# Masked heads summed by accumulating DMAs into two accumulators instead of by GpSimd additions

### What is the reference?

```python
q = xn @ wq.T                                  # 8 heads, two halves of 64
sim = einsum('pbnhd,hkpd->pbnhk', q, keys)     # 32 keys for each half
sx, ix = top_k(sim[0], 16); sy, iy = top_k(sim[1], 16)
scores, pk = top_k(sx + sy, 16)                # 16 best of all pairs, for each head
h = einsum('bnd,bnhkd->bnhk', xn, table_down[indices])
h = gelu(h) * softmax(scores)
out = einsum('bnhk,bnhkd->bnd', h, table_up[indices])

x = x + 0.5 * ffn(layernorm(x))
x = x + attention(layernorm(x))
x = x + 0.5 * ffn(layernorm(x))
```

### Which lines change?

`p_acc` gets a second accumulator for each of its two buffers: head 0 is masked straight into the even one, head 1 into the odd one. `w_buf` becomes a ring of four buffers. For heads 2 to 7 GpSimd no longer adds; it issues a DMA that adds the ring buffer to the accumulator of the head's parity, after the mask and after the DMA before it on the same accumulator has landed. `weigh` adds the two accumulators into `g_buf` and then multiplies by the gelu outputs: two GpSimd operations of 128x1024 where there was one. It is moved from unit 7 to unit 0 of the next step. The sixteen-fold counts are those of a DMA's semaphore.

```diff
+CHAINS = 2
+RING = 4
+CHAINED = HEADS // CHAINS - 1
...
-        w_buf = sb("w_buf", [P, 2, EXPERTS])
-        p_acc = sb("p_acc", [P, 2, EXPERTS])
+        w_ring = sb("w_ring", [P, RING, EXPERTS])
+        p_acc = sb("p_acc", [P, 2, CHAINS, EXPERTS])
...
+        def ring_slot(n, h):
+            return ((HEADS - CHAINS) * n.odd() + h - CHAINS) % RING
...
             def add_head(n, h):
 
-                added = n * (UNITS - 1) + (h - 1)
+                link = n * CHAINED + (h // CHAINS - 1)
+                added = (even_head_added, odd_head_added)[h % 2]
                 reach(pool, mask_done, n * UNITS + h + 1)
-                reach(pool, head_added, added)
-                nc.gpsimd.tensor_tensor(p_acc[:, n.odd(), :], p_acc[:, n.odd(), :],
-                                        w_buf[:, added.odd(), :], ALU.add).then_inc(head_added, 1)
+                reach(pool, added, link * 16)
+                pool.sem_inc(link_free, 1)
+                pool.dma_start(out=p_acc[:, n.odd(), h % 2, :], in_=w_ring[:, ring_slot(n, h), :],
+                               accum_op=ALU.add).then_inc(added, 16)
 
             def weigh(n):
 
-                reach(pool, head_added, (n + 1) * (UNITS - 1))
+                reach(pool, even_head_added, (n + 1) * (CHAINED * 16))
+                reach(pool, odd_head_added, (n + 1) * (CHAINED * 16))
+                reach(pool, gT_mm, n * 2)
+                nc.gpsimd.tensor_tensor(g_buf[:, :], p_acc[:, n.odd(), 0, :], p_acc[:, n.odd(), 1, :],
+                                        ALU.add).then_inc(chains_added, 1)
                 reach(pool, gelu_done, n + 1)
-                reach(pool, gT_mm, n * 2)
-                nc.gpsimd.tensor_tensor(g_buf[:, :], p_acc[:, n.odd(), :], act_h[:, n.odd(), :],
+                reach(pool, chains_added, n + 1)
+                nc.gpsimd.tensor_tensor(g_buf[:, :], g_buf[:, :], act_h[:, n.odd(), :],
                                         ALU.mult).then_inc(g_ready, 1)
 
             def one_round(j):
...
-                    if u > 0 and main:
+                    if u >= CHAINS and main:
                         add_head(main, u)
                     if u == 0 and ahead1:
                         parts(ahead1)
+                    if u == 0 and behind:
+                        weigh(behind)
                     if u == 1 and ahead2:
                         z_scale(ahead2)
-                    if u == 7 and main:
-                        weigh(main)
...
                 g = n * UNITS + h
                 reach(dve, exp_done, g + 1)
-                if h == 0:
-                    reach(dve, g_ready, n - 1)
-                    dst = p_acc[:, n.odd(), :]
+                if h < CHAINS:
+                    if h == 0:
+                        reach(dve, g_ready, n - 1)
+                    dst = p_acc[:, n.odd(), h, :]
                 else:
-                    added = n * (UNITS - 1) + (h - 1)
-                    reach(dve, head_added, added - 1)
-                    dst = w_buf[:, added.odd(), :]
+                    link = n * CHAINED + (h // CHAINS - 1)
+                    reach(dve, (even_head_added, odd_head_added)[h % 2], (link - 1) * 16)
+                    dst = w_ring[:, ring_slot(n, h), :]
```

More of the change, by code:

```diff
@@ L251, in build @@
         mask_done = sem("mask_done")
-        head_added = sem("head_added")
+        even_head_added = sem("even_head_added")
+        odd_head_added = sem("odd_head_added")
+        chains_added = sem("chains_added")
+        link_free = sem("link_free")
         g_ready = sem("g_ready")
```

### Where does the old version spend its time?

One profiled execution on the slowest core, in us unless ns is written; L12 is line 12 of the kernel. 1 busy time (PEld: TensorE's weight loads), 2 busy tenths in 40 slices (PEclk: granted clock), 3 DMA queues, 4 the chain that ended last, 5 costly groups with the idle time before them and its releaser, 6 DMA issues.

```text
span 2738.5 us, 36455 instructions
## 1 busy us (share of the span) xinstructions
PE 2036.4 (74%) x8373; PEld 1153.2 (42%) x8514; DVE 2501.6 (91%) x10040; ACT 1626.9 (59%) x3349; POOL 1572.9 (57%) x918
## 2 busy tenths in 40 slices
PE   5676767777777777877777777787877777786755
PEld 2353434444444444434434444443434444344432
DVE  7966999999999999999999999999999999997775
ACT  3554655656666665656666665565656666574544
POOL 3733565665655656565665656566565665655255
PEclk8888989889889887989898898888989898898876
DMA  3000000000000000000000000000000000000000
GB/s 141 1 1 1 1 1 3 1 3 0 1 2 0 2 0 2 0 0 2 0 3 0 3 0 1 2 0 3 0 1 2 0 2 0 2 1 0 3 2 2
DMA packets 5671, 13.17 MB, mean 5 GB/s; under 512 B 1040, under 2 KB 4240, under 8 KB 4816
## 3 DMA queue, kind: packets, MB, share of 16 engines
q1 hardware_dynamic: 5520, 11.75, 1.2%
HBM read 9.65 MB, written 2.10 MB: 4 GB/s over the span
## 4 chain that ended last, share of the span: by engine, by line
DVE 61%; PE 19%; ACT 9%; issue 9%; POOL 1%; DVEq 0%; DMA 0%; POOLq 0%; SPq 0%; ACTq 0%
DVE w_buf L956 13%; DVE a_att L997 7%; DVE x_all L1010 6%; DVE rest L890 4%; DVE neg_max L985 3%; ACT e_buf L642 3%; DVE cands_a L915 3%; DVE top L894 2%; DVE cands_b L922 2%; PE s_ps L450 2%; DVE top L887 2%; DVE mix L993 2%; PE att_m L520 2%; PE s_ps L446 2%; PE att_m L544 2%
## 5 line engine op out<-in xcount | busy, mean ns | idle before, releaser
L813 POOL TENSOR_TENSOR p_acc<-p_acc,w_buf 128x1024 f32<-128x1024 f32 x448 | 1067.0, 2382 | 713.2 <-DVE w_buf L956 712.5
L642 ACT ACTIVATE e_buf<-s_ps,bias 128x1024 f32<-128x1024 f32 x512 | 572.7, 1119 | 313.1 <-PE s_ps L450 285.1
L956 DVE SCALAR_TENSOR_TENSOR w_buf<-s_ps,thr,e_buf 128x1024 f32<-128x1024 f32 x448 | 571.0, 1275 | 28.2 <-ACT e_buf L642 26.9
L446 PE MATMUL s_ps<-select_sb,high_midT 128*128 128x512 bf16 x883 | 313.1, 426 | 159.0 <-DVE w_buf L956 113.6
L450 PE MATMUL s_ps<-select_sb,lowT 64*128 64x512 bf16 x1024 | 343.4, 419 | 0.5 <-issue 0.4
L997 DVE SCALAR_TENSOR_TENSOR a_att<-e_att,mix 128x256 f32<-128x256 f32 x256 | 297.1, 1200 | 4.5
L781 POOL TENSOR_TENSOR out_scale<-mean_sq,minus_half 128x2 f32<-128x2 f32 x128 | 90.1, 704 | 342.3 <-DVE mean_sq L1003 342.1
L528 PE MATMUL att_s<-xlT,t_sb 128*128 128x256 f32 x1024 | 277.9, 419 | 6.9 <-ACT t_sb L694 4.0
L1010 DVE SCALAR_TENSOR_TENSOR x_all<-r_sb,out_scale,x_all 128x128 f32 (+1 forms) x256 | 255.2, 1037 | 4.1 <-POOL out_scale L781 2.3
L699 ACT ACTIVATE e_att<-att_s,neg_max 128x256 f32<-128x256 f32 x512 | 235.2, 478 | 33.3 <-DVE neg_max L985 33.3
L537 PE MATMUL att_m<-ident_sb,a_att 128*128 128x128 f32 x512 | 99.4, 326 | 185.7 <-DVE a_att L997 127.6
(11 more groups left out here) (100 smaller groups left out, 4102.9 us busy)
## 6 DMA issues: line engine op xcount, KB each, us to landing
out<-x_all SPq DMA_DIRECT2D x16, 128.0 KB, 1.8
x_all<-x SPq DMA_DIRECT2D x1, 1792.0 KB, 20.1
wqa_sb<-wq_a SPq DMA_DIRECT2D x1, 1024.0 KB, 7.7
wka_sb<-wk_a SPq DMA_DIRECT2D x1, 1024.0 KB, 9.7
wva_sb<-wv_a SPq DMA_DIRECT2D x1, 1024.0 KB, 11.7
woT_sb<-woT SPq DMA_DIRECT2D x1, 1024.0 KB, 13.7
wn_sb<-wvT SPq DMA_DIRECT2D x1, 1024.0 KB, 15.9
wq_sb<-wq SPq DMA_DIRECT2D x1, 512.0 KB, 4.8
```

The costliest lines, as they stand in the source:

```text
L446: mm(s_ps[:, h % 2, half], high_midT[:, n.odd(), h, :], select_sb[:, half], start=True, stop=False)
L642: go(e_buf[:, h % 2, :], s_ps[:, h % 2, :], ACT.Exp, bias=bias[:, n.odd(), h:h + 1]).then_inc(exp_done, 1)
L813: nc.gpsimd.tensor_tensor(p_acc[:, n.odd(), :], p_acc[:, n.odd(), :], w_buf[:, added.odd(), :], ALU.add).then_inc(head_added, 1)
L956: v.scalar_tensor_tensor(dst, s_ps[:, h % 2, :], thr[:, n.odd(), h:h + 1], e_buf[:, h % 2, :], ALU.is_ge, ALU.mult).then_inc(mask_done, 1)
```

### How long did it take before?

| what | value |
|---|---|
| median of 3 runs | 2732.40 us (2731.06, 2732.40, 2736.49) |
| span of the profiled execution | 2738.5 us |
| VectorE (DVE) busy | 2501.6 us, 91% |
| TensorE (PE) busy | 2036.4 us, 74% |
| ScalarE (ACT) busy | 1626.9 us, 59% |
| GpSimd (POOL) busy | 1572.9 us, 57% |
| share of the chain of waits | DVE 61%, PE 19%, ACT 9%, issue 9%, POOL 1% |
| DMA, share of 16 engines' time | 1.2% for the one queue that the kernel issues on |

### What happened to the run time?

Change in run time: -12.7%.

The changed kernel takes 2391.06 us (median of 4 runs, 2385.52 to 2392.54), where the kernel before took 2734.44 us beside it (4 runs, 2731.06 to 2737.97). The ratio is 0.8734, with a 95% interval of 0.8718 to 0.8750: 343 us less.

What follows compares the result with a forecast made beforehand. The prediction took VectorE as the limit, held by GpSimd's additions: 389 us of holding less a fifth leaves 310 us, smaller operations' gains being set against new limits. It predicted 2420 us, range 2290 to 2640 us.

Steps and rivals of the forecast that it cites:

- VectorE is the limit, and GpSimd's additions cost through it: VectorE, busy 91% of the span: its two-SBUF-input operations are held until GpSimd tensor operations end; 389 us held in all.
- The sum: VectorE's attention mix 183 us, attention update 177, two-element mix at least 29: 389 us, less a fifth, leaves 310.
- TensorE and a late `g_buf`: TensorE, 2036 us busy, becomes a second limit and `g_buf`'s product waits for the last DMA; set against smaller operations' gains, unsized.
- The DMAs stay hidden: Accumulating 512 KB DMAs land in perhaps 7 us; a chain has two units per link, about 9.4 us after the change.
- The strongest rival: GpSimd's in-order waits: a 12 us link makes steps about 45 us, 64 taking 2880 us; slower by over 0.2%: 0.13.

### Why was the prediction right?

The prediction was 2420 us in a range of 2290 to 2640, and 2391.06 us were measured. The changed kernel is faster because the sums over the heads are no longer GpSimd tensor operations (but for one in seven), which had held up VectorE's own instructions. VectorE's busy time fell from 2501.6 to 2009.9 us for the same instructions, while its idle time grew by 143.5 us.

**VectorE is the limit, and GpSimd's additions cost through it.** Right. The prediction read this from durations: the attention mix had a median of 485 ns but a mean of 1200, the attention update 344 against 1037, and the longest ones lasted as long as one addition of 2382 ns. After, the medians are 482 and 344 ns and the means 596 and 401. Three runs show the cause. With GpSimd's additions put back into the new layout the kernel took 2722.3 us, ratio 1.0003 to before (0.9980 to 1.0025), so two accumulators, four buffers and a later product bring nothing by themselves. With additions of constants that nobody waits for, put beside the DMAs, it took 2640.9 us, 250 more than the changed kernel. With memsets in the same place, of 2.25 us each, it took only 2444.7 us, although GpSimd was then busy for 75% of the span: 88 pairs of the attention mix and 87 of the attention update ran beside a memset, none of them held. So VectorE's operations with two SBUF inputs were held by GpSimd operations that read SBUF, and not by those that only write. The masks, which have one input in PSUM, never took over 1287 ns in the kernel before.

The prediction named the operations with two SBUF inputs alone, and that is too narrow. An operation with one tensor in SBUF as its input can be held as well: the attention's normalization (`xl`) took 1.17 us instead of 0.34 beside a GpSimd tensor operation of 1.2 us, 14 times of 32, before and after the change alike. And the memsets held the small scaling of the thresholds all 61 times that they met it, 172 ns alone and up to 2507 ns beside one; that group grew from 11.8 to 52.2 us, more than any other of VectorE's in the kernel with the memsets.

The Trainium skill says the same in "SBUF — State Buffer", § SBUF: two separate sides: VectorE and GpSimd share a pair of ports that is locked for a whole instruction, and a VectorE operation with two SBUF inputs meets that lock only against a GpSimd operation that reads SBUF, while one in a two-port mode meets it against any. The trace agrees on the first: 2.85 us for a pair of the attention mix beside an addition of 2.37 us in the kernel before, 0.88 us beside a memset of 2.25 us. The threshold's scaling, held by memsets, behaves as the second; no run here shows which mode it was in.

**The sum.** The net was close, by terms that missed on both sides. For the attention mix, the attention update and the two-element mix the prediction found 389 us of holding and took off a fifth for GpSimd's remaining tensor operations, which left 310. Those three groups gave 155, 163 and 45 us (297.1 to 142.2, 255.2 to 92.3, 73.4 to 28.1), 363 in all. What stayed held is 256 x (596 - 482) = 29 us and 256 x (401 - 344) = 15 us, 44 of 389 or a ninth and not a fifth; and the two-element mix lost 45, not the 29 that it was bounded by. The rest of VectorE's fall, 491.7 - 363 = 129 us, came from smaller operations with two SBUF inputs, such as `next_best` (57.9 to 11.0 us) and `bias` (48.0 to 11.0). The prediction had set such gains against new limits without sizing either. That they nearly cancel, 129 us gained against 143.5 us of idle time, is what brought 2391 so near to 2420; it was not worked out.

**What was given back.** The prediction expected TensorE and a late `g_buf` to take something. With the DMAs left out the kernel took 2336.6 us, so 44 to 55 us is their whole price. The largest new wait was in nobody's sum: once in a round, 11 times, VectorE stood idle for up to 5.2 us at the jump of the loop, 56.6 us in all. With the DMAs left out VectorE still stood idle there for 2.6 to 2.8 us, 29.6 us in all, by the profile for ScalarE's exponential; with the loop written out and the DMAs kept the idle time was gone, and the kernel took 2319.8 us. From VectorE's branch to its next instruction it was 2.7 to 3.0 us in the kernel before, 3.0 to 3.2 without the DMAs and 5.5 in the changed kernel. So the jump had its 3 us all along, hidden before by a held operation, and the DMAs in flight add 2.5. The late `g_buf` was real and small: TensorE's waits for it rose from 33.0 us in 4 pieces to 150.4 us in 42 (matmuls and weight loads counted each, so twice for many), 69.7 us of them before matmuls, and of these 31.7 in the last four, at the end of the kernel. And 43.8 us more were waited for ScalarE's logarithm; that held instructions had covered this part before is the reading that fits, and was not tested.

The Trainium skill says in "Runtime: NRT & Kernel Launch", § Instruction fetch mechanics, that a taken branch to code outside the fetched window has to wait for a DMA of the target. The trace agrees: two packets of the instruction queue stand in each of the 11 stretches, and the last of them began 3.0 to 3.2 us after the branch while the accumulating DMA filled the DMA engines, against 0.9 to 1.3 us with the DMAs left out.

**The DMAs stay hidden.** Right for their landings, which were quicker than said: 0.88 us to issue and 4.6 us to land (4.5 to 6.6), where the prediction had 7. GpSimd waited 4.4 us in the whole run for landings that the profile names. The 44 to 55 us above are what this step left out. VectorE's operations were hardly touched by an issue: 87 pairs of the attention mix ran beside one at their plain length, and the threshold's scaling took 0.21 us instead of 0.17 beside one, 18 times of 21. The Trainium skill, "DMA: Bandwidth & Descriptors", § Anatomy of one DMA — SWDGE (gpsimd) path, fits a DMA from GpSimd as 2.0 us plus its bytes at 436 GB/s; an estimate by that page for 512 KB is 3.2 us. The 4.6 us measured for an accumulating one are longer, and the measurement decides.

**The strongest rival**, a link of 12 us that would have led to 2880 us, did not occur; a link took 4.6 us from its issue, under half of the 10.6 us that two units took before.

**TensorE's clock** was in no term. The granted clock rose from 0.856 to 0.911 of full speed as TensorE waited less, and its busy time fell from 2036.4 to 1880.4 us. It does not explain the gain, which stands in VectorE's own busy time; and with the additions in the new layout the clock was 0.874, also above before, at the time of before.

### What carries over to other kernels?

When an engine's instructions of one shape have a mean far above their median, and the longest last as long as an instruction of another engine, the cost is in being held up, and it stands in nobody's idle time: of the 91% that VectorE was busy here, 492 us went with the additions. Ask then which operations on VectorE read two SBUF tensors while GpSimd reads SBUF, and move the GpSimd work to something that does not read there as a tensor operation, such as an accumulating DMA, if its landing (4.6 us for 512 KB here) fits between two uses. Look also at small operations with one SBUF input, which even a memset on GpSimd held. Then look at what the DMAs fill: a loop's jump took VectorE 3 us by itself and 5.5 us with such a DMA in flight.

### What was unexpected of the hardware?

- A GpSimd memset of 2.25 us held none of 175 pairs of attention operations, which have two SBUF inputs, while an addition of 1.9 to 2.4 us held such operations to its end, even one of two elements (a mean of 1244 ns instead of 220). The same memset held a single-input operation of eight elements every time, 61 of 61.
- A DMA issue on GpSimd keeps it for 0.88 us and left all 87 pairs of the attention mix beside one at their plain length (the threshold's scaling took 0.21 us instead of 0.17); 201 MB of accumulation took 44.5% of the 16 DMA engines.
- A loop's jump took VectorE 2.7 to 3.2 us to its next instruction without such DMAs and 5.5 us with 512 KB in flight, as the packet of code came 2 us later. Held instructions can hide it, as in the kernel before.
